# Layer 0 of a CIN tower: its last chunk of shifts folded into fewer matmuls per block

### Which function is being tuned?

```
e = stack([tbl_f[ids[:, f]] for f in range(39)], axis=1)            # 1024 x 39 x 16
X0 = Xi = e
for W, b in ((W0, b0), (W1, b1), (W2, b2)):                         # W as 128 x 39 x Fi
    Xi = einsum('hjk,bjd,bkd->bhd', W, X0, Xi) + b                  # Fi = 39, then 128, 128
    res.append(Xi.sum(axis=2))
h = concat([concat(res, axis=1), dense_ctx], axis=1)                # 1024 x 400
h = relu(h @ W_top1 + b_top1); h = relu(h @ W_top2 + b_top2)
y = h @ W_top3
```

### Which lines change?

The 78 rows of shifts 18 and 19 were the seventh chunk. Shift 18's 39 rows now go as four pieces of 11, 11, 11 and 7 rows: chunks 1, 2, 4 and 5 get 11 rows each and have 128 rows. 18 rows of shifts 10 and 11 are loaded from other positions, so that chunk 3 keeps 117 rows (two of its three transfers are split in two). The last chunk holds shift 19 three times over, 117 rows: rounding gives high parts, and VectorE overwrites 39 of the rows (64 to 102, which hold each field once) with their low parts; the weights of that chunk are low ones in rows 0 to 38 and high ones in the rest, so one matmul does what three did. Six chunks of three matmuls and one of one make 19. A block's shifted loads are 27 transfers (3, 4, 4, 5, 4, 4, 3 for chunks 0 to 6) in place of 20, and x0's copies are 3 in place of 2 (the third has 11 rows). W0 and its mirror are loaded in 13 transfers each in place of one each, after VectorE has zeroed rows 96 to 127 of both buffers, and ahead of W1 on the queue. ScalarE makes one more small copy at the start. Buffers and the first transposes go from 117 to 128 rows.

```diff
 Z2_AT = {i: range(13 * i, 13 * i + 13) for i in range(3)}
-def shifts0(c):
-    return range(3 * c, min(3 * c + 3, SHIFTS))
+REST = CHUNKS0 - 1
+EXTRA = P - ROWS0
+EXTRA_AT = {1: 18, 2: 21, 4: 28, 5: 29}
+LOW_ROWS = slice(64, 64 + NF)
+def loads0(c):
+    if c == REST:
+        return [(i * NF, 19, NF) for i in range(3)]
+    pieces = []
+    for i in range(3):
+        s = 3 * c + i
+        if s == 10:
+            pieces += [(i * NF, s, 32), (i * NF + 32, 11, 7)]
+        elif s == 11:
+            pieces += [(i * NF, s, 28), (i * NF + 28, 10, 11)]
+        else:
+            pieces.append((i * NF, s, NF))
+    if c in EXTRA_AT:
+        pieces.append((ROWS0, EXTRA_AT[c], EXTRA))
+    return pieces
 def rows0(c):
-    return NF * len(shifts0(c))
+    return P if c in EXTRA_AT else ROWS0
+MOVED_WEIGHTS = (
+    (0, 3, 0, 3, 71), (71, 3, 32, REST, 7), (78, 3, 78, 3, 28), (106, 3, 2 * NF, REST, 1), (107, 3, 11, REST, 10),
+    (0, REST, NF, REST, NF), (NF, REST, NF, REST, NF), (2 * NF, REST, NF, REST, NF),
+    (ROWS0, 1, 0, REST, EXTRA), (ROWS0, 2, 21, REST, EXTRA),
+    (ROWS0, 4, 2 * NF + 28, 3, EXTRA), (ROWS0 + 3, 5, NF + 32, 3, 7),
+)
+W0_LOADS = 2 + len(MOVED_WEIGHTS)
 def terms_before(c, chunks):
...
                 else:
                     sp.wait_ge(s_x0rows[g % 2], x0_rows_count(g))
                 cols = slice(blk * COLS, (blk + 1) * COLS)
-                for i in range(1, 3):
-                    sp.dma_start(x0[g % 2][i * NF:(i + 1) * NF, cols], x0[g % 2][0:NF, cols]).then_inc(s_x0full[m % 2], 16)
+                for i, n in ((1, NF), (2, NF), (3, EXTRA)):
+                    sp.dma_start(x0[g % 2][i * NF:i * NF + n, cols], x0[g % 2][0:n, cols]).then_inc(s_x0full[m % 2], 16)
             def store_rows(g, fields):
                 sp.wait_ge(s_gathered[g % 2], 16 * NF * ((g + 1) // 2))
...
                 if k == 0:
                     sp.wait_ge(s_x0first, 2)
                 elif c == 0:
-                    sp.wait_ge(s_x0full[m % 2], 32 * ((m + 1) // 2))
+                    sp.wait_ge(s_x0full[m % 2], 48 * ((m + 1) // 2))
                 if k >= SLOTS:
                     sp.wait_ge(s_prods, k - SLOTS + 1)
-                for i, s in enumerate(shifts0(c)):
-                    sp.dma_start(x0_shifted[i * NF:(i + 1) * NF, k % SLOTS, :],
-                                 x0[g % 2][s:s + NF, blk * COLS:(blk + 1) * COLS]).then_inc(s_shifted[k % SLOTS], 16)
+                for r, s, n in loads0(c):
+                    sp.dma_start(x0_shifted[r:r + n, k % SLOTS, :],
+                                 x0[g % 2][s:s + n, blk * COLS:(blk + 1) * COLS]).then_inc(s_shifted[k % SLOTS], 16)
+            def load_w0(raw, name):
+                for c in (slice(0, 3), slice(4, REST)):
+                    sp.dma_start(raw[0:ROWS0, c, :], t[name][:, c, :]).then_inc(s_w0, 16)
+                for row, c, row0, c0, n in MOVED_WEIGHTS:
+                    sp.dma_start(raw[row:row + n, c, :], t[name][row0:row0 + n, c0, :]).then_inc(s_w0, 16)
             sp.dma_start(ids[:, 0, :], t["ids"][0:GROUP, :]).then_inc(s_ids0, 16)
-            sp.dma_start(w0_raw, t["w0"]).then_inc(s_w0, 16)
-            sp.dma_start(w0_mirror, t["w0_mirror"]).then_inc(s_w0, 16)
             sp.dma_start(ident[:], t["ident"]).then_inc(s_const, 16)
             sp.dma_start(own[:], t["own_row"]).then_inc(s_const, 16)
             sp.dma_start(bias0[:], t["b0"]).then_inc(s_const, 16)
             sp.dma_start(bias1[:], t["b1"].to_broadcast([P, H])).then_inc(s_const, 16)
             sp.dma_start(bias2[:], t["b2"]).then_inc(s_const, 16)
+            sp.wait_ge(s_w0zero, 2)
+            load_w0(w0_raw, "w0")
+            load_w0(w0_mirror, "w0_mirror")
             sp.dma_start(w1_raw[:, 0:NF, :], t["w1"]).then_inc(s_w1, 16)
             sp.dma_start(ids[:, 1:GROUPS, :],
                          t["ids"][GROUP:B, :].rearrange("(g p) f -> p g f", p=P)).then_inc(s_ids, 16)
...
             def repeat_rows(part, fields):
                 act.wait_ge(s_first[part], 16 * (fields.stop - fields.start))
-                act.activation(rows.rearrange("p (i f) d -> p i f d", f=NF)[:, :, fields, :],
+                act.activation(rows[:, 0:ROWS0, :].rearrange("p (i f) d -> p i f d", f=NF)[:, :, fields, :],
                                gathered[0][0:BLOCK, fields, :].unsqueeze(1).to_broadcast(
                                    [BLOCK, 3, fields.stop - fields.start, D]), ACT.Copy).then_inc(s_rows, 1)
             def load_shifted(k):
                 act.wait_ge(s_x0first, 2)
-                for i, s in enumerate(shifts0(k)):
-                    act.dma_start(x0_shifted[i * NF:(i + 1) * NF, k, :],
-                                  x0[0][s:s + NF, 0:COLS]).then_inc(s_shifted[k], 16)
+                for r, s, n in loads0(k):
+                    act.dma_start(x0_shifted[r:r + n, k, :], x0[0][s:s + n, 0:COLS]).then_inc(s_shifted[k], 16)
             def high(m, c):
                 k = CHUNKS0 * m + c
...
                 act.activation(parts[i % 4][:, 0:len(fields) * H], w1_raw[:, fields.start:fields.stop, :],
                                ACT.Copy).then_inc(s_w1ps, 1)
             repeat_rows(0, slice(0, EARLY))
+            act.activation(rows[:, ROWS0:P, :], gathered[0][0:BLOCK, 0:EXTRA, :], ACT.Copy).then_inc(s_rows, 1)
             repeat_rows(1, slice(EARLY, NF))
             act.wait_ge(s_firstturned, 1)
             act.activation(first_half(x0[0], 0), first_turned(0), ACT.Copy).then_inc(s_x0first, 1)
...
                 k = CHUNKS0 * m + c
                 dve.wait_ge(s_high, k + 1)
                 dve.wait_ge(s_prods, k + 1)
-                r = rows0(c)
-                dve.tensor_tensor(prods_lo[k % 2][0:r, :], prods[k % 2][0:r, :], prods_hi[k % 2][0:r, :].bitcast(F32),
+                r = LOW_ROWS if c == REST else slice(0, rows0(c))
+                out = prods_hi if c == REST else prods_lo
+                dve.tensor_tensor(out[k % 2][r, :], prods[k % 2][r, :], prods_hi[k % 2][r, :].bitcast(F32),
                                   ALU.subtract).then_inc(s_low, 1)
             def split_x1(m):
...
                 dve.wait_ge(s_lastsum, q + 1)
                 dve.tensor_copy(*last_copy(q, 1)).then_inc(s_lastcopy, 1)
+            dve.memset(w0_raw[96:P, :, :], 0.0).then_inc(s_w0zero, 1)
+            dve.memset(w0_mirror[96:P, :, :], 0.0).then_inc(s_w0zero, 1)
             dve.memset(dense[:], 0.0).then_inc(s_zeroed, 1)
             dve.memset(wt1_dense[:], 0.0).then_inc(s_zeroed, 1)
             for i in range(2):
                 dve.memset(x0_t[i][:, :, NF:NP2], 1.0).then_inc(s_zeroed, 1)
             dve.wait_ge(s_const, 16 * 5)
             dve.tensor_tensor(own_part[:], own[:, 0:PART], own[:, PART:TILE], ALU.add).then_inc(s_own, 1)
-            dve.wait_ge(s_w0, 32)
+            dve.wait_ge(s_w0, 2 * 16 * W0_LOADS)
             dve.tensor_tensor(w0_raw, w0_raw, w0_mirror, ALU.add).then_inc(s_w0sum, 1)
             dve.wait_ge(s_w0sum, 1)
             dve.wait_ge(s_w0hi, 1)
             dve.tensor_tensor(w0_lo[:], w0_raw, w0_hi[:].bitcast(F32), ALU.subtract).then_inc(s_w0lo, 1)
+            dve.wait_ge(s_w0lo, 1)
+            dve.tensor_copy(w0_hi[0:NF, REST, :], w0_lo[0:NF, REST, :].bitcast(F32)).then_inc(s_w0rest, 1)
             dve.wait_ge(s_w1hi, 1)
             for i, fields in enumerate(FIELDS):
                 dve.wait_ge(s_w1ps, i + 1)
...
                     pe.wait_ge(s_z0, m)
                 r = rows0(c)
                 pe.wait_ge(s_high, k + 1)
-                pe.matmul(ps_x1[:], w0_hi[0:r, c, :], prods_hi[k % 2][0:r, :], start=(c == 0), stop=False)
-                pe.matmul(ps_x1[:], w0_lo[0:r, c, :], prods_hi[k % 2][0:r, :], start=False, stop=False)
+                if c != REST:
+                    pe.matmul(ps_x1[:], w0_hi[0:r, c, :], prods_hi[k % 2][0:r, :], start=(c == 0), stop=False)
+                    pe.matmul(ps_x1[:], w0_lo[0:r, c, :], prods_hi[k % 2][0:r, :], start=False, stop=False)
                 pe.wait_ge(s_low, k + 1)
-                pe.matmul(ps_x1[:], w0_hi[0:r, c, :], prods_lo[k % 2][0:r, :], start=False,
-                          stop=(c == CHUNKS0 - 1)).then_inc(s_l0, 1)
+                pe.matmul(ps_x1[:], w0_hi[0:r, c, :], (prods_hi if c == REST else prods_lo)[k % 2][0:r, :],
+                          start=False, stop=(c == REST)).then_inc(s_l0, 1)
             def layer1(n, p, c):
                 w = len(FIELDS[c]) * H
...
             pe.wait_ge(s_first[0], 16 * EARLY)
             stay_warm(40)
             pe.wait_ge(s_first[1], 16 * (NF - EARLY))
-            pe.wait_ge(s_rows, 2)
+            pe.wait_ge(s_rows, 3)
             for i in range(2):
                 turn_first(i)
             turn_x0t(0)
             pe.wait_ge(s_w0lo, 1)
+            pe.wait_ge(s_w0rest, 1)
             for i in range(ROUNDS):
                 spread_x0(i)
             for c in range(CHUNKS0):
```

(30 more changed lines are left out.)

### What did one profiled run look like?

The page is one execution under the profiler, slowest core; times in us unless marked ns, Lnnn a source line. Parts: engine busy times, 40 slices in busy tenths (PEclk is TensorE's granted clock), DMA queues, the critical chain, the costliest instruction groups (busy, mean ns, idle before and its releaser), DMA issues.

```text
span 1310.1 us, 22953 instructions
## 1 busy us (share of the span) xinstructions
PE 1259.9 (96%) x6371; PEld 1030.4 (79%) x6371; DVE 1007.0 (77%) x2968; ACT 938.0 (72%) x3078; POOL 944.0 (72%) x978
## 2 busy tenths in 40 slices
PE   2599999999999999999999999999999999999999
PEld 1477878887888888888888878888788888888778
DVE  2088999768886788967897588967889678876873
ACT  3076888668886778867886688866788678875883
POOL 7777989757886788857897578967888445552562
PEclk9799999999999999999999999999999999999999
DMA  6146666645655466646656455654666366554350
GB/s 238 34 102 131 121 146 140 131 86 122 135 128 105 87 139 140 137 81 121 134 124 133 93 116 129 130 117 86 141 139 135 72 125 131 124 126 104 63 108 7
DMA packets 107420, 152.65 MB, mean 117 GB/s; under 512 B 57640, under 2 KB 63024, under 8 KB 107036
## 3 DMA queue, kind: packets, MB, share of 16 engines
q0 software_dynamic: 28128, 85.16, 35.4%
q1 hardware_dynamic: 78852, 65.55, 18.9%
q10 hardware_dynamic: 312, 0.48, 0.1%
HBM read 10.22 MB, written 0.00 MB: 8 GB/s over the span
## 4 chain that ended last, share of the span: by engine, by line
PE 87%; POOL 6%; ACT 4%; issue 2%; DMA 1%; DVE 0%; DVEq 0%
PE part L801 21%; PE part L805 20%; PE part L802 20%; POOL gathered L341 6%; PE ps_top L824 5%; PE ps_x L781 4%; PE ps_x L784 4%; PE ps_x L782 4%; PE ps_misc L815 3%; ACT terms L517 2%; PE ps_top L836 2%; ACT pair_sums L495 1%; PE ps_top L901 1%; PE ps_misc L769 1%; DMA terms<-terms 1%
## 5 line engine op out<-in xcount | busy, mean ns | idle before, releaser
L517 ACT ACTIVATE terms<-part,x_t 128x128 f32<-128x128 f32 x2560 | 702.2, 408 | 279.7 <-PE part L805 274.6
L684 DVE SCALAR_TENSOR_TENSOR terms<-part,x_t,terms 128x128 f32<-128x128 f32 x2304 | 643.3, 343 | 140.4 <-PE part L805 130.7
L801 PE MATMUL part<-w_hi,x_hi 128*128 128x512 f32 (+1 forms) x1280 | 510.2, 399 | 3.6 <-ACT terms L517 2.7
L805 PE MATMUL part<-w_hi,x_lo 128*128 128x512 f32 (+1 forms) x1280 | 498.2, 389 | 0.0
L802 PE MATMUL part<-w_lo,x_hi 128*128 128x512 f32 (+1 forms) x1280 | 497.8, 389 | 0.0
L341 POOL DMA_INDIRECT gathered<-in_tbl,ids x312 | 354.8, 1137 | 72.6 <-issue 60.7
L801 PEld LDWEIGHTS part<-w_hi,x_hi 128*128 128x128 f32 x1280 | 241.0, 188 | 65.3 <-DVE terms L684 12.2
L805 PEld LDWEIGHTS part<-w_hi,x_lo 128*128 128x128 f32 x1280 | 240.8, 188 | 51.3 <-DVE x_lo L652 0.3
L802 PEld LDWEIGHTS part<-w_lo,x_hi 128*128 128x128 f32 x1280 | 241.5, 189 | 46.5
L362 POOL TENSOR_TENSOR terms<-terms 128x640 f32<-128x640 f32 x126 | 196.8, 1572 | 39.8 <-DVE prods L639 27.3
L639 DVE TENSOR_TENSOR prods<-x_shifted,x 117x512 f32<-117x512 f32 (+1 forms) x224 | 160.4, 716 | 9.4 <-DMA x_shifted<-x 9.1
(11 more groups left out here) (82 smaller groups left out, 875.2 us busy)
## 6 DMA issues: line engine op xcount, KB each, us to landing
terms<-terms POOLq DMA_DIRECT2D x126, 640.0 KB, 5.4
x_shifted<-x SPq DMA_DIRECT2D x634, 78.0 KB
gathered<-in_tbl,ids POOLq DMA_INDIRECT x312, 2.4
x<-x SPq DMA_DIRECT2D x62, 78.0 KB
x<-gathered SPq DMA_DIRECT2D x273, 8.0 KB
pair_sums<-in_w SPq DMA_DIRECT2D x1, 2496.0 KB, 10.3
w<-in_w SPq DMA_DIRECT2D x1, 2496.0 KB
wt<-in_wt SPq DMA_DIRECT2D x1, 768.0 KB
```

Source lines behind the costliest of these rows:

```text
L517: ins = act.activation(terms[p][q][:, unit(i), :], part[:, k * H:(k + 1) * H], ACT.Copy, scale=x0_t[n % 2][:, 2 * p + q, j:j + 1])
L684: dve.scalar_tensor_tensor(out=total, in0=parts[group_of(n, p, c, q) % PARTS][:, k * H:(k + 1) * H], scalar=x0_t[n % 2][:, 2 * p + q, j:j ...
L801: pe.matmul(out, hi, w1_hi[:, f, :], start=True, stop=False)
L805: pe.matmul(out, lo, w1_hi[:, f, :], start=False, stop=True).then_inc(s_part, 1)
```

### How fast was the old version?

| | |
|---|---|
| median of 3 timed runs | 1313.06 us (1312.8 to 1313.1) |
| profiled execution, its own time | 1311.94 us |
| profiled execution, span | 1310.1 us |
| TensorE matmul (PE) busy | 1259.9 us, 96% of the span |
| VectorE (DVE) busy | 1007.0 us, 77% |
| ScalarE (ACT) busy | 938.0 us, 72% |
| GpSimd (POOL) busy | 944.0 us, 72% |
| share of PE in the chain that ended last | 87% |
| granted TensorE clock, 80 us to the end | 1.00 |
| loads of shifted rows | 640 transfers of 78 KB, 634 from SyncE and 6 from ScalarE |

### What was expected?

The prediction took TensorE to bound the kernel where the change acts: 1313.1 - 14.4 (fewer matmuls) + 3 (blocks with stored rows) + 3 (start) = 1304.7 us. It forecast 1304.5 us, range 1299 to 1313.

### What happened to the run time?

New time over old: 1.0413, so slower.

The changed kernel takes 1367.59 us (median of 4 runs, 1365.26 to 1368.55) against 1313.0 us, a ratio of 1.0413 with a 95% interval of 1.0395 to 1.0431. It is 54.6 us slower. The profiled span went from 1310.1 to 1365.3 us. One point of the change is to be read more exactly: of shift 18's rows chunks 1 and 2 hold 11 each and chunk 3 holds 18 (one pair of fields stands there twice), and the rows of shifts 11 and 10 that these displace stand in the added rows of chunks 4 and 5.

The account below looks back on a forecast made before the run.

Parts of the forecast that it names:

- TensorE's gain: In 31 blocks between layer 1's steps, two matmuls fewer each at 0.233 us give 14.4 us, all on the path.
- In an ordinary block that is about 30 issues in 37 us and stays hidden: On SyncE's queue in blocks without stored rows, eight more transfers a block were claimed to cost no time.
- a loss of 3 us in all: In blocks with the 39 stored rows, SyncE's further issues cost 0 to 2 us in each of seven groups.
- VectorE's slack: Behind the blocks with stored rows, VectorE was said to catch up, keeping the loss at 3 us in all.
- Several of them only 7 or 11 rows: In blocks with stored rows, eight more SyncE issues, several this small, take 4 to 7 us against about 5 left.
- The start: ScalarE issues nine loads in place of six, 1.1 us each, before its copies and high parts: 3 us later, on the path.
- The W0 loads: At the start, the longer chain of W0 and W1 loads ends before the first gathered rows at 42 us.
- The way to the other side: SyncE's queue cannot catch up in stored-row blocks; TensorE stands 21 us, about 1322 us; chance of slower 0.12.

### Why was the prediction wrong?

The prediction was 1304.5 us, and the kernel took 1367.6 us. The main cause: SyncE's queue became the bound. The eight further transfers a block make 161 issues in a group of four blocks instead of 129, and these need 159.5 us, more than the 153.5 us that TensorE needed for a group before. The kernel before with some of its transfers merely cut in two, 30 issues a block like the changed kernel, the same bytes and still 21 matmuls, took 1368.1 us; the changed kernel with seven of the eight further transfers left out (its 11-row pieces are missing, so layer 0's sum is not complete) took 1301.7 us.

- **TensorE's gain: right in kind and nearly in size.** The prediction took two matmuls a block at 0.233 us, 14.4 us. Where the queue did not bound, a group took 151.8 us in place of 153.5, so 1.7 us where 8 x 0.233 = 1.9 was said; over the whole run the changed kernel with seven of the eight further transfers left out was 10.9 us under the kernel before.
- **"In an ordinary block that is about 30 issues in 37 us and stays hidden", and in the blocks with stored rows a loss of 3 us in all: the step that failed.** Each block was looked at by itself, and the 39 row stores, which fall on one block in four, were set against the one place where the queue seemed tight, with 0 to 2 us for each of seven groups. But the queue carries what it owes from block to block, so the sum has to be made over the whole group: 4 x (27 + 3) + 39 + 2 = 161 issues. Of a group's 159.5 us about 5.3 are waits for x0's copies to land (42.1 us in 8 places); the rest is 154.2 / 161 = 0.96 us an issue. By that price the 129 issues before took about 124 of 153.5 us, and 32 more at 0.96 are 30.7 us where 29.6 were left. The waits for x0's copies come on top, 1.8 us a group before and 5.3 after. The queue's other waits in the kernel before said it too: 140.4 + 18.3 + 45.5 us for products and gathered rows, 25.5 us for each of eight groups, less than the 30.7. Nothing stands there to catch up with, and VectorE's slack is no help against an average.
- **"Several of them only 7 or 11 rows": no discount.** In the changed kernel three loads of 39 rows took 2.45 us from the first issue to the end of the last, and four, one of them of 11 rows, 3.24 us. So the 11-row issue took 0.79 us, as a whole one:

```profile
145.68 2.45 SPq L317 DMA_DIRECT2D x_shifted<-x  x3
...
495.45 3.24 SPq L317 DMA_DIRECT2D x_shifted<-x  x4
```

  The Trainium skill, page "Perfetto Trace Analysis", section "DMA Instruction — HWDGE (DVE, Sync)", says that such a row covers the wait for the descriptor generator and its use, and not the movement of the data. The trace agrees: a product starts 1.7 us after the last of its issues has ended.
- **Bytes were not the cause.** The change moves 9% more on this queue (71.71 MB for 65.55), but the kernel with cut transfers moved 65.56 MB in place of 65.55 and lost the same time; and with all bytes kept and 12 issues a group given to ScalarE the kernel took 1312.7 us. The Trainium skill, page "DMA: Bandwidth & Descriptors", section "Issuing engines are not separate DMA queues", says that starting transfers from several engines saves only the time of the issuing sequencer, usually small beside the transfer itself. Here it was the time that bound the kernel, and moving 12 of 161 issues gave back 54.9 us.
- **The start: said 3 us, measured 1.1 us** (layer 0's first sum was read at 76.31 in place of 75.18 us). The mechanism was another, though. ScalarE's nine loads took 7.95 us where six had taken 6.83, and as they began 1.4 us earlier (56.42 in place of 57.78 us), ScalarE came to its copies at 64.42 us, before the 64.66 of the kernel before. From the first issue to the first sum it took 19.9 us in place of 17.4, and what came late was the block's last product, at 73.28 in place of 72.36 us: VectorE waited 1.40 us for its load, behind SyncE's 18 issues in place of 14 (15.21 us in place of 12.91). The W0 loads were not on the path: with all of them kept and seven of a block's eight further transfers left out the first sum was read at 73.67 us. (W0 and its mirror go in 14 transfers each, two large and twelve small ones, not in 13.) But the blocks behind it, up to the sixth, lost 19.2 us more. In the first group the queue has little reserve (in the kernel before it waited 12.0 us for products and gathered rows in the 171 us from 76 to 247, where the mean of all groups is 25.5 in 153.5), and a long stall has a second price: between 80 and 200 us the granted clock was 0.93 on average where it had been 1.00.
- **The way to the other side named the right mechanism and put it at 1322 us.** It was sized by two late products a group. A queue that is over its time for the whole group makes them late from then on: VectorE waited 94.2 us in 46 places, where two in each of seven groups are 14. (Its terms add up to 1322.7 us, as the main sum does to 1304.7, where 1304.5 was forecast.)

The time lost, from the two traces: 20.3 us up to the sixth block, 35.9 us in the six groups behind it, 1.0 us given back at the end, 55.2 us in the profiled spans. TensorE's idle time doubled, from 50.2 to 100.4 us (span less busy), and its busy time rose by 5.0 us in spite of 64 matmuls fewer.

### What carries over to other kernels?

A queue is an engine: before you trade matmuls for transfers, count the issues over a whole period of the schedule, with the rare ones in it, times the microseconds of an issue as the trace shows it, and set that against the period. If the queue's waits for its consumers, per period, are no longer than the issues you add, the queue becomes the bound, however small the transfers are. The issues may still be affordable on another engine's queue: here 12 a group on ScalarE brought the steady groups to 151.7 us. The count holds in between as well: with 20 of a group's 32 further issues left on SyncE its queue still waited 47.5 us for products and gathered rows, where 204.2 - 8 x 20 x 0.96 = 50.6 would be left. The first period has to be counted by itself: 16 further issues a group cost nothing in the steady groups and 11.9 us ahead of them.

### What did the runs show of the hardware?

- A load's issue on SyncE's queue took 0.55 us at the least and 0.75 us in the median, but up to 2.8 us; over all of a group's issues the mean, with the gaps between them, was 0.96 us. The row for the 855 loads of the changed kernel (least, median and most in ns):

```profile
L317 SPq DMA_DIRECT2D x_shifted<-x x855: 554/751/2827, 56.4 to 1287.6; - x171
```

  A median would have understated the queue by a fifth. What the long issues wait for was not tried.
- A long stall can cost clock as well. In the changed kernel TensorE stood for 7.68 us and then went on at the low clock (a row is start, duration, and behind it the idle time and what ended it):

```profile
148.77 0.80 PE L849 MATMUL part<-w_hi,x_hi 128*128 128x512 f32 x1 [7.68 <-DVE terms L727]
...
151.93 0.63 PE L849 MATMUL part<-w_hi,x_hi 128*128 128x512 f32 x1
...
152.35 0.63 PE L850 MATMUL part<-w_lo,x_hi 128*128 128x512 f32 x1
...
156.50 0.39 PE L849 MATMUL part<-w_hi,x_hi 128*128 128x512 f32 x1
...
156.73 0.40 PE L850 MATMUL part<-w_lo,x_hi 128*128 128x512 f32 x1
```

  Start to start a matmul took 0.42 us and later 0.23 us. The eleven matmuls from 148.77 to 153.63 us took 4.86 us, which at 0.233 would be 2.6, so this low clock cost about 2.3 us, an estimate, behind a stall of 7.68. The granted clock of these stretches (busy time and number of instructions of PE, PEld, DVE, ACT and POOL, then the clock, DMA share, GB/s) was 0.51, the 1.2 GHz level, and then 1.00, the 2.4 GHz level:

```profile
145.00:154.00 9.00, 5.23 (x13) 4.15 (x14) 5.70 (x18) 4.38 (x16) 6.50 (x9) 0.51 0.25 53
154.00:164.30 10.30, 10.30 (x54) 8.27 (x53) 9.05 (x27) 8.77 (x31) 8.79 (x9) 1.00 0.37 76
```

  From 80 to 200 us together it was 0.93, and 1.00 in the kernel before. The Trainium skill, page "TensorE: Matmul & The Clock Gate", section "What's actually happening", says that the throttled state is the default and that activity lifts it. The trace agrees: the low clock stands behind the long stall and goes when the matmuls have run again.
